# A first mixer whose feature products take squared rows instead of a norm row, and edge masks beside the output projection

**Profiler page.** How to read it: one execution, slowest core, us unless ns; L and a number is a source line. 1 busy time by engine, 2 the same in 40 slices (tenths; PEclk the granted TensorE clock), 3 DMA queues, 4 the chain that set the end, 5 groups by cost and what they waited for, 6 DMA issues and landing times.

```text
span 2787.7 us, 27687 instructions
## 1 busy us (share of the span) xinstructions
PE 2659.2 (95%) x11062; PEld 1898.1 (68%) x11062; DVE 1509.8 (54%) x2831; ACT 762.1 (27%) x1292; POOL 343.0 (12%) x199
## 2 busy tenths in 40 slices
PE   6999998889999797999999999999989999999999
PEld 4656666556995697877777775555755786557776
DVE  7933222468973997898778998121242562330211
ACT  0023224103861575222122221420001331432000
POOL 0778787000000000000000000000000000000000
PEclk9999999999999898999999999999999999998999
DMA  9222312534001202300111003100351000221011
GB/s 315 47 27 24 47 2 36 155 108 151 2 16 42 56 1 86 117 1 1 68 64 33 23 23 115 43 0 34 75 157 31 35 1 1 66 79 68 23 34 44
DMA packets 131165, 156.75 MB, mean 56 GB/s; under 512 B 95468, under 2 KB 100422, under 8 KB 129254
## 3 DMA queue, kind: packets, MB, share of 16 engines
q1 hardware_dynamic: 60317, 154.51, 17.8%
q0 software_dynamic: 70720, 0.47, 2.6%
HBM read 112.40 MB, written 42.17 MB: 55 GB/s over the span
## 4 chain that ended last, share of the span: by engine, by line
PE 50%; DVE 7%; ACT 2%; DMA 1%; SPq 1%; issue 1%; DVEq 0%; ACTq 0%
PE psum L490 49%; DVE arena L1695 2%; DMA arena<-residual 1%; SPq L1978 1%; DVE arena L1697 0%; DVE arena L1696 0%; DVE arena L1688 0%; ACT arena L1008 0%; ACT arena L1013 0%; DVE arena L1360 0%; DVE arena L1761 0%; PE psum L501 0%; DVE arena L1229 0%; DVE arena L1694 0%; DVE arena L1687 0%
## 5 line engine op out<-in xcount | busy, mean ns | idle before, releaser
L490 PE MATMUL psum<-arena 128*125 128x384 f32 (+15 forms) x9992 | 2529.8, 414 | 65.8 <-issue 17.6
L490 PEld LDWEIGHTS psum<-arena 128*125 128x125 f32 (+6 forms) x9992 | 1774.7, 191 | 796.4 <-issue 176.7
L1949 POOL DMA_INDIRECT count_matrix<-arena x170 | 338.0, 1988 | 146.7 <-DMA count_matrix<-arena 99.2
L1695 DVE RECIPROCAL arena<-arena 128x500 f32<-128x500 f32 x60 | 196.7, 3278 | 2.1
L1442 DVE CUSTOM_DVE_ANT_0 arena<-arena 125x1250 bf16<-125x1250 bf16 (+1 forms) x100 | 139.3, 1458 | 7.1 <-ACT arena L1041 6.6
L1529 DVE TENSOR_TENSOR arena<-arena 125x1250 f32<-125x1250 f32 x80 | 116.4, 1454 | 23.3 <-ACT arena L988 20.4
L1962 POOL MEMSET arena<- 125x60 f32 x1 | 0.2, 208 | 987.9 <-PE psum L490 987.9
L985 ACT ACTIVATE arena<-arena 125x1250 f32<-125x1250 f32 x80 | 107.0, 1337 | 53.4 <-PE psum L490 53.3
L895 ACT ACTIVATE arena<-psum 128x500 f32<-128x500 f32 (+1 forms) x90 | 39.6, 534 | 299.6 <-PE psum L501 299.4
L1532 DVE SCALAR_TENSOR_TENSOR arena<-arena 125x1250 f32<-125x1250 f32 x80 | 116.9, 1461 | 2.8
L988 ACT ACTIVATE arena<-arena 125x1250 f32<-125x1250 f32 x80 | 105.9, 1323 | 13.5 <-DVE arena L1529 13.5
(11 more groups left out here) (190 smaller groups left out, 1487.9 us busy)
## 6 DMA issues: line engine op xcount, KB each, us to landing
arena<-in_ffn_w SPq DMA_DIRECT2D x3, 4608.0 KB, 14.6
count_matrix<-arena SPq DMA_DIRECT2D x2, 6250.0 KB, 28.8
arena<-in_gat_w SPq DMA_DIRECT2D x5, 2304.0 KB, 9.7
arena<-count_matrix SPq DMA_DIRECT2D x20, 546.9 KB
residual<-arena SPq DMA_DIRECT2D x30, 336.0 KB
arena<-residual SPq DMA_DIRECT2D x30, 336.0 KB
arena<-residual SPq DMA_DIRECT2D x10, 672.0 KB
residual<-arena SPq DMA_DIRECT2D x10, 672.0 KB
```

The lines of the kernel that those rows point to most:

```text
L490: return pe.matmul(o, lhsT, rhs, start=start, stop=stop, skip_group_check=share)
L1695: now(dve.reciprocal(t_, t_))
L1949: pool.indirect_dma_start(counts[k], bass.IndirectOffsetOnAxis(ap=IDX_I[0:T, c:c + 1].bitcast(U32), axis=0), COUNT[0:T, c:c + 1], None, co ...
```

**Timings so far.**

| what | before |
|---|---|
| median of three runs | 2790.53 us |
| profiled execution, its own time | 2789.39 us |
| its span | 2787.7 us |
| TensorE matmul busy | 2659.2 us, 95% |
| VectorE busy | 1509.8 us, 54% |
| ScalarE busy | 762.1 us, 27% |
| GpSimd busy | 343.0 us, 12% |
| granted TensorE clock, mean | 0.98 |
| zeros of the two count matrices issued | at 32.7 us |
| mixer ends (its output is turned) | at 477.4 us |
| one score tile, 12 records of 392 columns | 4.12 us |
| one mask, 10 turns | 1.25 us |
| one row turned for scores, 10 turns | 1.3 us |
| half a tile of projection, 12 records of 384 columns | 3.92 us |
| ScalarE square of 96x500 | 618 ns |
| VectorE drains of 96x500 and 32x500, each | 734 and 745 ns |
| VectorE in one mask: sum, own block, copy, three drains | 1.46, 0.29, 0.81, 1.59 us |
| VectorE add of 125x768, and drain of a projection's half | 0.96 and 0.56 us |
| ten masks waiting for their sum on TensorE, in total | 11.8 us |
| first projection ends | at 647 us |

**Reference program.**

```python
# mixer of layer 0: 8 heads of 96 features, 256 random features
q, k = q * D ** -0.5, k * D ** -0.5
q_norm = jnp.sum(q * q, axis=-1, keepdims=True) * 0.5
k_norm = jnp.sum(k * k, axis=-1, keepdims=True) * 0.5
phi_q = jnp.exp(jnp.einsum('bhnd,md->bhnm', q, rf) - q_norm)
phi_k = jnp.exp(jnp.einsum('bhnd,md->bhnm', k, rf) - k_norm)
kv = jnp.einsum('bhnm,bhnd->bhmd', phi_k, v)
numerator = jnp.einsum('bhnm,bhmd->bhnd', phi_q, kv)
denominator = jnp.einsum('bhnm,bhm->bhn', phi_q, phi_k.sum(axis=2))
out = numerator / jnp.maximum(denominator, 1e-06)   # then out @ proj_w.T + proj_b
# graph attention: 20000 edges and 1250 loops; softmax over the edges that end in a node
e = leaky_relu(as_[src] + ad_[dst]); e = exp(e - segment_max(e, dst)[dst])
```

**Change tried.** Keys now come before queries in each block. Squares no longer go through a product: for each chunk of 500 or 250 columns ScalarE squares rows 0-31, 32-63 and 64-95 of a block's own head into rows 96-127 of QT or KT and of two scratch tiles, and the 32 rows of the fourth head into rows 96-127 of its tile or a third scratch; VectorE adds them up there. The random features have -0.5 in rows 96-127, and the feature products contract all 128 rows. The zeros of the count matrices are issued right behind the value weights and their bias, ahead of the other constants and of the query-key weights. The ones beside the score tiles are set by VectorE and no longer by GpSimd behind its scatters. All ten masks stand ahead of the ten half tiles of the first five projection tiles, with two pairs of count buffers, and VectorE sums tile j + 1 behind mask j. One turned row and the maxima move later. In the second mixer the first two tiles of the residual are loaded right behind the expert layer's stores.

```diff
+ASROW_AFTER = {8: 2}
+MAXIMA_AFTER = {5: 5, 6: 4, 7: 4, 8: 4, 9: 23}
...
+        QT, KT, SQ1, SQ2 = (mem(QK_AT + 3072 + i * N, N) for i in range(4))
+        SQ3 = ROW[1][:, 0:500]
...
+        CS_OTHER = [mem(F_AT + 7108, N), mem(ROW_AT + 2 * D, N)]
...
-                for i, x in enumerate("qk"):
+                for i, x in ((1, "k"), (0, "q")):
                     for c, (n0, n) in enumerate(CH):
                         b = fill("V", (x, blk, c))
                         for k in range(KD):
                             last = mm(b[:, 0:n], QKW[blk % 2][:, i, k, :], XT[:, k, n0:n0 + n], k == 0, k == KD - 1)
                         last.then_inc(v_filled, 1)
 
-            def norms(h):
-
-                pe.wait_ge(squares_made, 6 * h + 6)
-                for x, squared in (("kn", K2), ("qn", Q2)):
-                    for c, (n0, n) in enumerate(CH):
-                        b = fill("A", (x, h, c))
-                        mm(b[0:MD + 1, 0:n], HALVES[0:MD, 0:MD + 1], squared[0:MD, n0:n0 + n],
-                           True, True).then_inc(a_filled, 1)
-
             qk(0)
...
+                blk = 3 * (h // 4) + min(h % 4, 2)
+                pe.wait_ge(folded, 6 * blk + 3)
                 for i in range(5):
                     b = fill("A", ("pk", h, i))
                     for j in range(2):
                         t = 2 * i + j
-                        last = mm(b[0:T, j * RF:(j + 1) * RF], kt[0:MD + 1, t * T:(t + 1) * T], RFT[0:MD + 1, :], True, True)
+                        last = mm(b[0:T, j * RF:(j + 1) * RF], kt[:, t * T:(t + 1) * T], RFT, True, True)
                     last.then_inc(a_filled, 1)
-                pe.wait_ge(a_drained, A_AT[("qn", h, 2)] + 1)
+                pe.wait_ge(folded, 6 * blk + 6)
                 for m in range(2):
                     for c, (n0, n) in enumerate(CH):
                         b = fill("A", ("pq", h, m, c))
-                        mm(b[:, 0:n], RFT[0:MD + 1, m * 128:(m + 1) * 128], qt[0:MD + 1, n0:n0 + n],
+                        mm(b[:, 0:n], RFT[:, m * 128:(m + 1) * 128], qt[:, n0:n0 + n],
                            True, True).then_inc(a_filled, 1)
                 pe.wait_ge(a_drained, A_AT[("pk", h, 4)] + 1)
...
                 natural_product("A", ("h", 0, t, 0), WS8, HALF + 2 * H0, XT, tile=t)
-                if t >= MASKS_BEHIND:
-                    mask(t - MASKS_BEHIND)
             pe.wait_ge(a_drained, A_AT[("h", 0, NT - 1, 0)] + 1)
             column_rows(("asrow", 0, 0), ASC[:, 0, :])
             column_rows(("asrow", 0, 1), ASC[:, 1, :])
             pe.wait_ge(wp_loaded, 16)
             for t in range(NT):
-                if t < LATE_MASKS:
-                    mask(NT - LATE_MASKS + t)
                 for half in range(2):
+                    if 2 * t + half < NT:
+                        mask(2 * t + half)
                     natural_product("V", ("proj", t, half), WP, HALF, AT, n0=half * HALF, tile=t)
                 if t in ASROW_AFTER:
                     column_rows(("asrow", 0, ASROW_AFTER[t]), ASC[:, ASROW_AFTER[t], :])
...
-            def squares(h):
-
-                blk = 3 * (h // 4) + min(h % 4, 2)
-                qt, kt = (QT, KT) if h % 4 < 3 else (QT3, KT3)
-                for x, source, squared in (("q", qt, Q2), ("k", kt, K2)):
+            def squares(blk):
+
+                r = blk % 3
+                low = slice(MD, 128)
+                for xi, (x, t, t3) in enumerate((("k", KT, KT3), ("q", QT, QT3))):
                     for c, (n0, n) in enumerate(CH):
+                        cols = slice(n0, n0 + n)
                         act.wait_ge(v_drained, V_AT[(x, blk, c)] + 1)
-                        act.activation(squared[0:MD, n0:n0 + n], source[0:MD, n0:n0 + n],
+                        for i, o in enumerate((t, SQ1, SQ2)):
+                            act.activation(o[low, cols], t[32 * i:32 * i + 32, cols], ACT.Square)
+                        if r > 0:
+                            act.wait_ge(folded, 6 * blk + 3 * xi + c)
+                        act.activation(t3[low, cols] if r == 0 else SQ3[low, 0:n], t3[32 * r:32 * r + 32, cols],
                                        ACT.Square).then_inc(squares_made, 1)
-
-            def norms(h):
-                qt, kt = (QT, KT) if h % 4 < 3 else (QT3, KT3)
-                for x, o in (("kn", kt), ("qn", qt)):
-                    for c, (n0, n) in enumerate(CH):
-                        act.wait_ge(a_filled, A_AT[(x, h, c)] + 1)
-                        b = bank((x, h, c))
-                        act.activation(o[MD:MD + 1, n0:n0 + n], b[MD:MD + 1, 0:n], ACT.Copy).then_inc(a_drained, 1)
 
             squares(0)
             for h in range(MH):
-                if h % 4 < 3:
-                    norms(h)
                 for i in range(5):
                     act.wait_ge(a_filled, A_AT[("pk", h, i)] + 1)
...
                         act.activation(PQ[:, m, n0:n0 + n], b[:, 0:n], ACT.Exp).then_inc(a_drained, 1)
-                if h + 1 < MH:
-                    squares(h + 1)
-                if h % 4 == 2:
-                    norms(h + 1)
+                if h in BLOCK_AFTER:
+                    squares(BLOCK_AFTER[h])
...
-            dve.memset(RFT[MD:MD + 1, :], 1.0).then_inc(norm_row_made, 1)
+            dve.memset(RFT[MD:128, :], -0.5).then_inc(norm_row_made, 1)
...
-                for i, x in enumerate("qk"):
+                low = slice(MD, 128)
+
+                def fold(i, c):
+
+                    n0, n = CH[c]
+                    cols = slice(n0, n0 + n)
+                    t, t3 = ((QT, QT3), (KT, KT3))[i]
+                    dve.wait_ge(squares_made, 6 * blk + 3 * (1 - i) + c + 1)
+                    if r > 0:
+                        step(dve.tensor_tensor(t3[low, cols], t3[low, cols], SQ3[low, 0:n], ALU.add))
+                    now(dve.tensor_tensor(t[low, cols], t[low, cols], SQ1[low, cols], ALU.add))
+                    dve.tensor_tensor(t[low, cols], t[low, cols], SQ2[low, cols], ALU.add).then_inc(folded, 1)
+
+                behind = None
+                for i, x in ((1, "k"), (0, "q")):
                     for c, (n0, n) in enumerate(CH):
                         dve.wait_ge(v_filled, V_AT[(x, blk, c)] + 1)
                         b = bank((x, blk, c))
...
                                                QKB[0:MD, i, 4 * g + r:4 * g + r + 1], float(MD) ** -0.5, ALU.add, ALU.mult))
                         dve.tensor_scalar((QT3, KT3)[i][part, n0:n0 + n], b[MD:128, 0:n], QKB3[MD:128, r, i, 4 * g + 3:4 * g + 4],
                                           float(MD) ** -0.5, ALU.add, ALU.mult).then_inc(v_drained, 1)
+                        if behind is not None:
+                            fold(*behind)
+                        behind = (i, c)
...
+            dve.wait_ge(m0_small, 96)
...
+            dve.memset(HN_LOW[0:T, :, :, C0:C0 + 1], 1.0).then_inc(h_ones, 1)
...
-                now(dve.tensor_tensor(c, c, CS_OTHER[0:T], ALU.add))
+                now(dve.tensor_tensor(c, c, CS_OTHER[j % 2][0:T], ALU.add))
...
-            def mask(j):
-
-                count_sum(j)
+            def mask(t, half):
+
+                j = 2 * t + half
+                if j >= NT:
+                    return
                 dve.wait_ge(count_summed, j + 1)
...
+                if j + 1 < NT:
+                    count_sum(j + 1)
...
 
-            for j in range(NT - LATE_MASKS):
-                mask(j)
+            count_sum(0)
...
-                if t < LATE_MASKS:
-                    mask(NT - LATE_MASKS + t)
-                project("proj", t, SLOT_M, ROW[5])
+                project("proj", t, SLOT_M, ROW[5], mask)
                 for _ in range(MAXIMA_AFTER.get(t, 0)):
                     maximum(0, *maxima.pop(0))
...
-            pool.wait_ge(v_filled, V_AT[("num", MH - 1, 1)] + 1)
-            pool.wait_ge(wa_made, 1)
-            pool.memset(HN_LOW[0:T, :, :, C0:C0 + 1], 1.0).then_inc(h_ones, 1)
...
+            row_load(0, "mix0_bv", bv_loaded)
+            sp.wait_ge(zeros_made, 1)
+            for k in range(2):
+                load(counts[k].rearrange("(p c n) o -> p c (n o)", p=128, c=NT),
+                     ZERO.unsqueeze(1).to_broadcast([128, NT, N]), zeros_written)
...
                 if j >= 2:
                     vf(("mask", j - 2, 2))
                     sp.wait_ge(v_drained, V_AT[("mask", j - 2, 0)] + 1)
-                for k, o in enumerate((CS[j % 2], CS_OTHER)):
-                    if k == 1 and j > 0:
-                        sp.wait_ge(count_summed, j)
+                for k, o in enumerate((CS[j % 2], CS_OTHER[j % 2])):
                     tile_load(o, counts[k][j * T * N:(j + 1) * T * N, :].rearrange("(p n) o -> p (n o)", p=T),
                               count_loaded[j % 2])
 
-            for j in range(NT - 2):
-                count_load(j)
-            residual(0, x, SLOT_M, res[XMID0], behind=lambda t: count_load(NT - 2 + t) if t < 2 else None)
```

(96 more changed lines are left out.)

7 lines of the change are left out of this document (removed).

**Estimate beforehand.** TensorE was taken to bound the first mixer, then the scatters the first mask, then TensorE the projection, with 5 us for VectorE. 2790.5 - 60 (first projection) - 5 (second mixer's residual) = 2726 us, range 2714 to 2745.

**Effect.** Run time went down by 1.8%.

The changed kernel takes 2739.1 us (median of 4 runs, 2734.88 to 2742.77); the kernel before, run beside it, 2789.2 us. The ratio is 0.9818, 95% interval 0.9802 to 0.9834: 50 us or 1.8% faster. The forecast was 2726 with a range of 2714 to 2745, so the time lies inside the range and 13 us of the forecast gain did not come.

The account below looks back on a forecast made before the run.

Parts of the forecast that it names:

- The norm products are removed from a stretch in which TensorE sets the pace: First mixer: 96x97 products go; squares and adds stay hidden behind twelve products of 5.2 us, but for about 1 us.
- That is worth 38 us: First mixer: without norm products of 38.9 us in sum it ends 38 us earlier, near 439 instead of 477.
- TensorE then waits about 3 us for the first mask: Behind the score tiles, which end near 484 with two turned rows: first mask ready near 487, some 3 us of wait.
- the scatters start and end 13 us earlier: GpSimd's scatters: zeros issued near 11 instead of 32.7 us, behind 3 MB less, put them 13 us earlier.
- What the wait costs is its own length: Before the first mask: TensorE's wait was booked at some 3 us, with no term for a lower clock.
- Masks, projection and one turned row take 92 us: First projection: ten masks of 1.25 us, twenty half tiles of 3.92 and one turned row of 1.3 cost 92 us.
- 5 more because VectorE has 5.6 us of work for each 5.2 of TensorE: First projection: 5 us added for VectorE, with some 5.6 us of work for each 5.2 us of TensorE.
- The first projection ends 61 us earlier: End of first projection: near 586 instead of 647; with 1.3 us of turned rows behind it, 60 us gained.
- The residual's early load in the second mixer: Second mixer: earlier residual tiles take most of a single wait of 8.5 us; 5 us booked, with some reserve.
- The strongest way to slower: First mixer: squares and folds hold TensorE 12 us in each of six blocks, scatters not earlier: 2800 us; slower 0.02.

**Why the prediction was right in its direction and short by 13 us.**

The change made the kernel 50 us faster (2789.2 to 2739.1 us); the forecast was 2726 us, with a range of 2714 to 2745. **The main cause of the gain** is that the ten score tiles, about 40 us of TensorE, no longer stand behind the scatters of the edge counts, which occupy GpSimd until 487 to 489 us in either kernel, but run in their shadow. From the scatters' end to the end of the first projection it took 158.5 us before and 115.7 after. Both halves of the change have a part in it: a mixer that ends earlier, and score tiles that wait neither for GpSimd's ones nor for a mask between them. The shorter mixer alone, put into the kernel before, gave 1.0017 times its time, and TensorE waited 42.6 us for GpSimd instead of 11.5. Everything but the shorter mixer gave 0.9887, 31 us, of which the residual's early load in the second mixer is 8 to 10; all together gave 0.9818. How the rest of the 31 us divides between the ones, the order of the masks and the count buffers was not measured.

Point by point:

- *The norm products are removed from a stretch in which TensorE sets the pace, and ScalarE and VectorE hide the squares and their sums.* Right in the main: TensorE's new waits in the mixer are about 2 us, where I expected about 1.
- *That is worth 38 us, by the 38.9 us of busy time of those groups.* The size was off: the mixer became 31.7 us shorter (338.5 to 306.8 us). A group's busy time contains the tail of the last record of each burst, which overlaps what comes next. The pace is read from two ends in a long burst. Here are VectorE's drains of two neighbouring chunks in the kernel before, each behind twelve products of 500 columns:

```profile
159.78 0.73 DVE L1338 TENSOR_SCALAR arena<-psum,arena 96x500 f32<-96x500 f32 x1 [4.04 <-PE psum L490]
...
164.81 0.73 DVE L1338 TENSOR_SCALAR arena<-psum,arena 96x500 f32<-96x500 f32 x1 [3.52 <-PE psum L490]
```

  5.03 us for twelve are 0.419 us each. The 64 norm products of 500 columns and 32 of 250 (half of it each) then make 33.5 us, and 2 us of new waits leave 31.5, against the measured 31.7. The Trainium skill, page Perfetto Trace Analysis, in its opening note, calls matmul busy time a bad metric for judging how close a kernel is to its limit, because matmuls are pipelined; the trace agrees that it misleads, with 0.461 us of busy time for each norm product (29.5 through 64) against 0.419.
- *TensorE then waits about 3 us for the first mask, since the scatters start and end 13 us earlier.* **This is the step that failed.** They started 9.4 us earlier and ended only 1.1 us earlier (487.4 us), the first mask came at 498.4 us instead of 487, and TensorE waited 10.8 us. Two things were wrong. The start was booked too early: the zeros were issued 21.7 us earlier, at 11.0 us as foreseen, but had landed only 9.4 us earlier, and 2.0 MB of other loads (by the transfers' sizes) had moved behind them and not 3. And the row of 170 scatters was taken to last as long wherever it starts; it took 425.2 us instead of 416.9, and the gaps beyond its even pace of 2.29 us sum to 36.2 us instead of 27.9. With the zeros issued late again the start moved by 8.8 us and the end by 4.5, so an earlier start is worth about half. Most of what was lost in that pair lies in the first scatters, which wait for their own completion while weights are still being loaded. With 20 of the 170 scatters left out the wait was gone, the projection ended 15.8 us earlier and the kernel was 10 us (by the ratios) to 14 us (by the spans) faster. That is the price of the whole wait with the lower clock behind it, of which 3 us had been booked.
- *What the wait costs is its own length.* Missed: the granted clock was 0.65 in the 12 us with the wait and 0.76 in the 11 us behind them, and the first mask with its half tile took 8.3 us instead of 5.4. The records mix the two levels, 1.2 and 2.4 GHz. The Trainium skill, page TensorE: Matmul & The Clock Gate, section What's actually happening, says that the throttled state is the default and activity releases it; the trace agrees, with a clock of 0.50 from 455 to 489 us, inside the 42.6 us wait of the kernel that had the shorter mixer alone.
- *Masks, projection and one turned row take 92 us, and 5 more because VectorE has 5.6 us of work for each 5.2 of TensorE.* It took 104.7 us (498.4 to 603.1), some 3 of them by the clock. The rest is a wrong limit: the count loads set the pace of 6.24 us for a mask and half a tile, with the DMA engines at a share of 1.00 (264 GB/s). With one of the two matrices loaded it was 5.45 us at a share of 0.62, with VectorE's work unchanged, VectorE no longer waited for loads behind the first, and the kernel was 8 to 13 us faster, about 5 of them by an earlier first mask. VectorE's price was also too high: its add of 0.96 us comes once for a whole tile, so the times before the change sum to 5.2 us for a mask and half a tile and not 5.6.
- *The first projection ends 61 us earlier, 60 after a row turned later.* It was 43.9 and 42.4: 11 us for the late first mask, and 7 to 8 for the pace and the clock. Against these stand 2 us of a slip: a first mask at 487 with 92 and 5 us behind it ends at 584, where I wrote 586.
- *The residual's early load in the second mixer takes away most of a wait of 8.5 us; I booked 5.* Right and booked too low: the wait is gone, from the attention heads' first product to the end the kernel is 9 us shorter, and with that load late again it came back (8.7 us) and the kernel took 8 us longer by the medians, 10 by the ratios. This surplus of 4 us made up for a part of what the first layer lacked, which was luck.
- *The strongest way to slower, squares and folds that hold TensorE in each block.* It did not come: an add of squares took VectorE 0.68 us and fitted between the drains. The scatters did start earlier, by 9.4 us.

The 6 us that were counted too much for the mixer cost next to nothing in the end: TensorE had to wait for the scatters anyway.

**What to carry to other kernels.**

Find what runs beside the stage that you shorten, and when it ends. A stage that ends earlier gains only as much work as can be put between its end and the next thing that everything waits for; here a mixer some 30 us shorter was worth nothing alone and 16 to 19 us beside the reordering, and nearly all of the forecast's shortfall in this stage came from two other resources, the scatters' end and the DMA engines' share, and from the lower clock behind the wait. When loads are moved beside a compute stage, add up their bytes against the rate that the trace shows before sizing the stage by its engines.

**What the runs showed of the hardware that was not expected.**

- An earlier start of a long row of dependent indirect DMAs did not carry through: 170 scatters took 416.9 us in the kernel before and 425.2 in the changed one, and from 417 to 427 us over the profiled kernels with all of them, with the same instructions. Before 90 us the kernels that start early lose 4.0 to 5.5 us beyond the even pace, the others 0.6 to 1.0.
- ScalarE's square of 32 rows by 500 columns takes 617 ns and that of 96 rows 618 ns, so squaring 128 rows in four pieces costs four times one piece.
- A wait of 10.8 us on TensorE cost about 3 us more behind it, by the lower clock of the first products.
